# Windowed attention: the two normalisations placed between the two halves' bias, maximum and shift

### What does this kernel compute?

```python
qkv = x @ w_qkv                                   # x is layer-normalised
q, k, v = map(to_win, jnp.split(qkv, 3, axis=-1))
dots = jnp.einsum('bhwid,bhwjd->bhwij', q, k) * scale + bias
dots = dots.at[:, :, -nWW].add(ul)
dots = dots.at[:, :, nWW - 1::nWW].add(lr)
attn = jax.nn.softmax(dots, axis=-1)
out = jnp.einsum('bhwij,bhwjd->bhwid', attn, v)
...
out = out @ w_out + b_out
```

### Which lines change?

On VectorE the two normalisations of image m-1, which stood behind everything that is done to the scores of image m, now stand between the bias and maximum of half 0 and those of half 1. The shift of half 1 comes last. On ScalarE the copy of the turned outputs of image m-1, which stood behind both exponentials of image m, now stands between them.

```diff
@@ act_step
             if has(m):
                 act_exp(act, m, i, 0)
-                act_exp(act, m, i, 1)
             if has(m - 1):
                 act_keep_ot(act, m - 1)
+            if has(m):
+                act_exp(act, m, i, 1)
             if at := unit(6):
                 moe.w_up.act_hi(act, *at)
@@ dve_step
             if has(m):
                 dve_bias_max(dve, m, 0)
-                dve_bias_max(dve, m, 1)
-                dve_shift(dve, m)
             if has(m - 1):
                 dve_normalise(dve, m - 1, 0)
                 dve_normalise(dve, m - 1, 1)
+            if has(m):
+                dve_bias_max(dve, m, 1)
+                dve_shift(dve, m)
             if at := unit(4):
                 route.front.dve_lo(dve, at[0], at[1])
```

### What does the profiler show before the change?

The page is one execution under the profiler, slowest core; times in us unless marked ns, Lnnn a source line. Parts: engine busy times, 40 slices in busy tenths (PEclk is TensorE's granted clock), DMA queues, the critical chain, the costliest instruction groups (busy, mean ns, idle before and its releaser), DMA issues. The chain is left out here.

```text
span 1403.2 us, 31740 instructions
## 1 busy us (share of the span) xinstructions
PE 1048.7 (75%) x8682; PEld 933.4 (67%) x8683; DVE 804.0 (57%) x2971; ACT 614.2 (44%) x1352; POOL 733.2 (52%) x944
## 2 busy tenths in 40 slices
PE   6787777887741889995344555525999999999992
PEld 5566666665631777884233444425999999999992
DVE  3767777677763444443577888862444444444444
ACT  4656565666631322231544656622333333333330
POOL 4345655556553777776356777762333333333335
PEclk9989888788965555556555555556999999999996
DMA  4101000000115444443411121115444444444435
GB/s 108 70 21 32 28 27 23 27 27 31 30 37 148 135 126 128 130 128 97 170 36 51 53 69 55 59 44 189 155 158 164 161 159 155 154 154 161 164 111 187
DMA packets 85021, 138.92 MB, mean 99 GB/s; under 512 B 22934, under 2 KB 58646, under 8 KB 84438
## 3 DMA queue, kind: packets, MB, share of 16 engines
q1 hardware_dynamic: 62312, 103.84, 22.8%
q0 software_dynamic: 17920, 27.04, 5.8%
q10 hardware_dynamic: 4704, 7.04, 1.5%
HBM read 41.45 MB, written 35.49 MB: 55 GB/s over the span
## 5 line engine op out<-in xcount | busy, mean ns | idle before, releaser
L1350 POOL DMA_INDIRECT m_done<-m_y_sb,m_x_in x304 | 291.0, 957 | 360.7 <-DVE m_y_sb L1421 291.8
L1415 DVE TENSOR_TENSOR m_ht<-m_h_ps,m_silu 114x512 f32<-114x512 f32 (+1 forms) x296 | 183.4, 620 | 264.1 <-PE m_h_ps L1375 132.0
L1375 PE MATMUL m_h_ps<-m_x_lo,m_w_now 128*114 128x256 f32 (+1 forms) x1024 | 305.6, 327 | 13.7 <-DVE m_x_lo L1401 7.0
L1155 POOL DMA_INDIRECT m_sent<-m_rows,m_slot x256 | 252.7, 987 | 104.5 <-issue 81.3
L1388 PE MATMUL m_y_ps<-m_w_down,m_ht 114*128 (+1 forms) x2048 | 297.0, 289 | 1.6 <-issue 1.5
L1388 PEld LDWEIGHTS m_y_ps<-m_w_down,m_ht 114*128 114x128 f32 (+1 forms) x2048 | 280.7, 209 | 7.4 <-issue 4.0
L1408 ACT ACTIVATE m_silu<-m_h_ps 114x512 f32<-114x512 f32 (+1 forms) x296 | 159.9, 540 | 281.8 <-PE m_h_ps L1375 279.5
L1375 PE MATMUL m_h_ps<-m_x_hi,m_w_now 128*114 128x256 f32 (+1 forms) x1024 | 278.6, 301 | 0.0
L1375 PEld LDWEIGHTS m_h_ps<-m_x_lo,m_w_now 128*114 128x114 f32 (+1 forms) x1024 | 202.5, 198 | 36.7 <-issue 25.4
L1375 PEld LDWEIGHTS m_h_ps<-m_x_hi,m_w_now 128*114 128x114 f32 (+1 forms) x1024 | 205.0, 200 | 0.0
L1397 ACT ACTIVATE m_x_hi<-m_x_t_ps 128x256 fp32r<-128x256 f32 x152 | 58.4, 384 | 140.2 <-PE m_x_t_ps L1359 131.2
(11 more groups left out here) (196 smaller groups left out, 1908.7 us busy)
## 6 DMA issues: line engine op xcount, KB each, us to landing
m_w_now<-m_w_up_both SPq DMA_DIRECT2D x72, 684.0 KB, 3.6
m_x_in<-m_sent SPq DMA_DIRECT2D x152, 130.0 KB, 2.7
m_w_now<-m_w_up_both SPq DMA_DIRECT2D x80, 128.0 KB, 2.0
m_w_up_raw<-in_m_w_up SPq DMA_DIRECT2D x16, 342.0 KB, 3.2
m_done<-m_y_sb,m_x_in POOLq DMA_INDIRECT x304, 2.1
m_sent<-m_rows,m_slot POOLq DMA_INDIRECT x256, 2.3
back<-m_done SPq DMA_DIRECT2D x16, 256.0 KB, 6.8
back<-m_done ACTq DMA_DIRECT2D x16, 256.0 KB, 7.2
```

The lines of the kernel that those rows point to most:

```text
L1155: nc.gpsimd.indirect_dma_start(out=moe.sent, out_offset=bass.IndirectOffsetOnAxis(ap=slot[i][:, k, t:t + 1], axis=0), in_=rows[i][:, t, k] ...
L1350: nc.gpsimd.indirect_dma_start(out=moe.done, out_offset=bass.IndirectOffsetOnAxis(ap=x_in[i][:, s, 2 * C:2 * C + 1].bitcast(U32), axis=0), ...
L1375: last = nc.tensor.matmul(bank[b][0:hidden, c * ROWS:(c + 1) * ROWS], w_now[i % KEPT][:, at:at + hidden], x[i % 4][:], start=x is x_lo, st ...
L1415: nc.vector.tensor_tensor(ht[k][:], h2_ps[b][0:hidden, 0:WIDE], silu[b][:], ALU.mult).then_inc(h_kept.sem, 1)
```

### How long did it take before?

| | before |
|---|---|
| median of 3 runs | 1405.09 us (1404.49 to 1405.32) |
| the profiled execution | 1404.99 us, span 1403.2 us |
| PE, PEld busy | 1048.7 us (75%), 933.4 us (67%) |
| DVE busy | 804.0 us (57%) |
| ACT busy | 614.2 us (44%) |
| POOL busy | 733.2 us (52%) |

### What was predicted before the run?

The prediction took a loop across engines, with no engine full, to set the attention step. A gain of 0.95 us for 31 steps gave 29 us, hence 1376 us, range 1350 to 1394.

### Did it help?

The edit saved 4.6% of the run time.

The changed kernel took 1343.20 us (median of 8, 1338.37 to 1345.63), the kernel before, timed beside it, 1406.51 us: a ratio of 0.9543 (0.9524 to 0.9562), or 63 us less.

A forecast was written before the change was run, and what follows sets the result against it.

The forecast's parts named there:

- The normalisation can begin 1.9 us sooner, and TensorE's wait goes.: VectorE, attention steps: normalisation can start at 241.2 instead of 243.18 us, nearly removing TensorE's 1.98 us wait before turning the outputs.
- Part is given back through the late second exponential; 0.95 us a step remain, 29 us.: Attention steps: normalisations delay the second shift and exponential, hence ScalarE's u copy; 0.95 us for 31 steps remains, 29 us.
- A shorter wait may also spare slow stretches; that could double the gain, and widens the range downwards.: TensorE's u product takes 2.08 us after a long wait, 1.16 us elsewhere; sparing this could double the 29 us gain.
- VectorE might stand waiting for the value products: 1415 us.: In-order VectorE waits while second-half scores lie ready; late exponential delays ScalarE's u copy 0.3 us a step; chance of slower 0.07.

### Why the prediction named the right direction and half the size

**The main cause.** The change made the kernel 63 us faster (1406.5 to 1343.2 us) by two effects, and the larger one is TensorE's clock. Runs with extra, unused turnings in TensorE's wait for the normalisation held the clock at its full level in either order of the work. The old order then took 1363.3 us and the new one 1335.0 us: 28 us apart. That is what the order is worth by itself. The other 35 of the 63 us come from the low clock: holding the clock up brought 41 us in the old order (the kernel before took 1404.2 us beside it), and only 8 us in the new one, which had by then lost most of what the low clock cost. (The 8 us compare times of two series; by the ratios to the kernel before in each it is 5 us.) The extra turnings shorten nothing otherwise: in a run with fewer of them, light steps (explained below) took 9.4 us without low clock and 12.4 to 12.6 us with 6.7 or 6.8 us of it.

**How the clock came into it.** The steps, from one image's first bias to the next one's, come in two kinds: those at whose end VectorE has routing choices to make (heavy), and the others (light). Behind the routing work, early in the light steps, TensorE stood 3.3 to 4.3 us waiting for the normalisation in eleven of thirteen (2.0 us in the other two); behind that wait its matmuls ran at 1.2 in place of 2.4 GHz, and they are the ones that lead to the next scores. One such bundle, from the projection to the scores, took 5.6 us at the low clock and 3.0 us at the full one. Of the 12.2 us of a light step 6.3 us were at the low clock. With the change the longest wait is about 2.3 us. The light steps have 3.3 us of low clock on average, six of twelve having none, and take 9.4 us. The Trainium skill (TensorE: Matmul & The Clock Gate, What's actually happening) says that the throttled state is the default and that activity releases it; the filled runs agree, since nothing but extra activity took the low clock of images 5 to 31 from 99 us to none. The same page (Terms) puts the penalty at the throttled time times one minus the clock ratio, which for 99 us would be an estimated 50 us and for 58 us an estimated 29 us. Measured over the same images were 38 us in the old order (322.7 us, and 284.4 us with the clock held) and 10 us in the new one (271.6 and 261.8 us), and the measurement decides. Low clock costs little where TensorE isn't what the step waits for: in the changed kernel light steps with 3.4 us of it took 8.9 and 9.0 us, those with none 8.2 to 8.8 us, and only those with 6.8 us or more took 10.5 to 11.3 us.

**"The normalisation can begin 1.9 us sooner, and TensorE's wait goes."** Right for the most part. From the first half's bias to the turning of the outputs it was 4.66 us before and 2.70 us after on average, and TensorE's wait for the normalisation fell from 76.6 to 24.1 us. For the other step of a pair I allowed at most the 1.13 us that TensorE waited there; there too 1.9 us went (4.66 to 2.79 us).

**"Part is given back through the late second exponential; 0.95 us a step remain, 29 us."** For the order alone the size is right: at held clock 1.72 us a pair, or 0.86 us a step, and 28 us in all. The mechanism fits: with both orders at full clock ScalarE's copy of u has no idle time ahead of it in the new one (11.1 us in the old one). It wasn't tested by a run of its own. That the sum came so near is in part luck: I gave the light step of a pair twice the gain of the heavy one (1.1 and 0.5 us, or 1.9 and 1.0 us where the wait is longer), and it is the other way round, 0.75 us in the light and 0.97 us in the heavy step.

**"A shorter wait may also spare slow stretches; that could double the gain, and widens the range downwards."** This is the step that failed. I had the row (a u product of 2.08 us beside one of 1.16 us) and the idle time in front of it, named the effect, and left it out of the sum. It was no tail: every light step from image 5 on had 3.4 us or more of low clock, and one without it takes 9.4 us in the same order where the average was 12.2. The term that the sum put at nothing was 35 us. Nor did the range follow from the sentence: twice 29 us is 1347 us, and the range ended at 1350.

**What I didn't see** is what ScalarE's half of the change does. With VectorE's part alone the kernel took 1363.8 us, with ScalarE's part alone 1405.2 us against 1407.2 us (no difference), with both 1343.2 us. Left behind the late second exponential, the copy of the turned outputs kept TensorE's projection waiting for 44.6 us; between the exponentials it costs 13.1 us of waiting.

**"VectorE might stand waiting for the value products: 1415 us."** It didn't. VectorE's busy time from image 5 to 31 is the same (237.3 and 236.2 us), and its wait for the projection's result fell from 59.7 to 9.1 us.

**A smaller move gives the order's part without the clock's.** With only the shift moved behind the normalisations (and ScalarE's copy as in the change) the kernel took 1378.4 us, 29 us less, while the low clock lasted 96 us against 99. Its heavy steps and its two light ones without low clock add up to 20.4 us a pair, where the old order takes 21.9 us and the whole change 20.2 us with the clock held: this move has nearly all of the order's worth. It wasn't run with the clock held.

**Open** is what exactly tips the clock. Behind the waits of 3.3 to 4.3 us in the kernel before, the low clock followed every time, and behind those that extra turnings had cut to 1.3 us or less it didn't. In between it went either way: in the kernel before it followed two waits of 1.6 us and two of 2.0 us, and not the others of 1.6 us; in the changed kernel it followed six waits of 2.3 us and not those of 2.0 and 2.1 us. Nor is the wait for the normalisation all: in the changed kernel five stretches of 3.4 us at the low clock lie in heavy steps in which TensorE didn't wait for it at all, but some 0.8 us for ScalarE's copy.

### What carries over to other kernels?

When TensorE's clock falls in the same place of every step, price it in the sum: compare the same matmul bundle at both clock levels and count how often it stands on the loop. An order that shortens TensorE's longest wait can be worth more through the clock than through the wait, but need not: with the shift alone moved the long waits were still 3.0 to 3.5 us and the low clock stayed. To split the two, fill the wait with unused matmuls in both orders and compare them with each other. And when one engine's work is reordered, look at what the neighbour's list now puts behind the instruction that comes late.

### What was not expected of the hardware?

Extra work made a kernel faster. 28 turnings that nobody uses in each light step and 10 in the others took the kernel before from 1404.2 to 1363.3 us (0.9699), with a granted clock of 1.00 in the attention where it had been 0.77 to 0.91; and 14 in every second step took the changed kernel from 1343.2 to 1335.0 us. With fewer of them (12 and 6) the low clock came back in eight of thirteen light steps of the traced run, and the gain was 14 us.
